# The fourth group's routing moved ahead of the first expert tiles in a language-model tower with eight experts

## The diff under test

DVE works the fourth group's GELU sum and second norm ahead of the third group's slots and the early counts. The second tile's weight copy moves behind those counts. The fourth group's choice moves ahead of tile 1's gating. Its slots move from after tile 2 to after tile 1, ahead of `early_table(1)`. PE splits `first(i)` in two so that the logits of group 3 stand between the halves for tile 1. Its positions follow `second(0)` and not `second(1)`, and `find_ends(1)` moves behind the transposes of tiles 0 to 2. ACT loads its Silu table ahead of the first tile's copy, and makes the second copy of group 3's rows right behind the gate of tile 1. POOL scatters group 3's rows ahead of the first two results. No work is added or left out.

```diff
--- before.py
+++ after.py
@@ -368,12 +368,9 @@
                                       ysb[i][:, :], None, bounds_check=bound, oob_is_err=False
                                       ).then_inc(s_ys, 16)
 
-            for g in range(NG - 1):
+            for g in range(NG):
                 scatter_rows(g)
-            scatter_result(0)
-            scatter_result(1)
-            scatter_rows(NG - 1)
-            for i in range(2, NTILES):
+            for i in range(NTILES):
                 scatter_result(i)
 
         @block.vector
@@ -782,11 +779,11 @@
             dve.wait_ge(s_table, 2)
             dve.wait_ge(s_w, 16 * NE)
             expert_weights(0)
-            expert_weights(1)
+            add_gelu(3)
+            norm("x3")
             find_slots(2)
             early_counts(1)
-            add_gelu(3)
-            norm("x3")
+            expert_weights(1)
 
             for i in range(NTILES):
                 if i + 2 < NTILES:
@@ -795,15 +792,16 @@
                     if i + 2 == FULL[1]:
                         dve.wait_ge(s_table, 6)
                     expert_weights(i + 2)
+                if i == 1:
+                    choose(3)
                 gated(i)
                 weigh(i)
                 if i == 0:
                     early_owners(1)
                 if i == 1:
+                    find_slots(3)
                     early_table(1)
-                    choose(3)
                 if i == 2:
-                    find_slots(3)
                     late_counts()
                 if i == 3:
                     late_owners()
@@ -948,12 +946,14 @@
                 act.wait_ge(s_gw, chunk_of(i) + 1)
                 a.activation(ysb[i][:, :], ps_o[sides(i)][:, 0:D], ACT.Identity, scale=gate_w[:, i:i + 1]).then_inc(s_oe, 1)
 
-            turn_copy(0)
             act.wait_ge(s_rowt, 1)
             a.activation(warm[:, :], row_t[:, 0:2], ACT.Silu)
+            turn_copy(0)
             turn_copy(1)
             for i in range(NTILES):
                 gate(i)
+                if i == 1:
+                    second_rows(3)
                 if i in CHUNKS:
                     router_gates(CHUNKS.index(i))
                 if i + 2 < NTILES:
@@ -963,8 +963,6 @@
                     copy_xnT(3)
                 if i >= 1:
                     keep(i - 1)
-                if i == 1:
-                    second_rows(3)
                 if i == 5:
                     token_gates()
                 if i == MIX_AT + 1:
@@ -1110,6 +1108,8 @@
                     pe.wait_ge(s_uT, NG)
                     pe.wait_ge(s_const, 1)
                 pe.wait_ge(s_seen, part + 2)
+                if part == 2:
+                    pe.wait_ge(s_table, 4)
                 te.matmul(ps_tab[0:NE, 0:1], seen[:, part + 2, :], ones_b[:, 0:1], start=True, stop=True).then_inc(s_cnt, 1)
 
             def find_ends(part):
@@ -1150,8 +1150,6 @@
             positions(2)
             count_rows(1)
             idle_products(3, ps_vs)
-            find_ends(1)
-            idle_products(1, ps_vs)
 
             def turn(i):
                 pe.wait_ge(s_xt[i], 16)
@@ -1161,7 +1159,7 @@
                     pe.wait_ge(s_te, i)
                 te.transpose(ps_t[:, 0:P], xt[:, i, 0:D], ident[:, :]).then_inc(s_tp, 1)
 
-            def first(i):
+            def first_gate(i):
                 pe.wait_ge(s_wb, i + 1)
                 pe.wait_ge(s_te, i + 1)
                 if i >= 2:
@@ -1172,6 +1170,8 @@
                     ins = te.matmul(ps_g[i % 2][:, c * P:(c + 1) * P], w1b[i % 4][:, c * P:(c + 1) * P],
                                     xT[i % 2][:, :], start=True, stop=True)
                 ins.then_inc(s_gate, 1)
+
+            def first_linear(i):
                 if bank_user(i) is None:
                     pe.wait_ge(s_gel, 2 * NG - 1)
                     if i > 0:
@@ -1182,6 +1182,10 @@
                     ins = te.matmul(ps_l[sides(i)][:, c * P:(c + 1) * P], w1b[i % 4][:, (2 + c) * P:(3 + c) * P],
                                     xT[i % 2][:, :], start=True, stop=True)
                 ins.then_inc(s_lin, 1)
+
+            def first(i):
+                first_gate(i)
+                first_linear(i)
 
             def second(i):
                 at = pe.value_load(tile_wi[0:1, i:i + 1], min_val=0, max_val=(NE - 1) * WE)
@@ -1226,22 +1230,24 @@
                 if i + 2 < NTILES:
                     turn(i + 2)
                 if i == 0:
+                    find_ends(1)
                     idle_products(2, ps_vs)
                 if i == 0:
                     turn_last_x()
-                if i + 1 < NTILES:
+                    first_gate(1)
+                    logits(3)
+                    first_linear(1)
+                    list_tiles(1)
+                elif i + 1 < NTILES:
                     first(i + 1)
-                if i == 0:
-                    list_tiles(1)
                 if i == FULL[0]:
                     pe.wait_ge(s_table, 4)
                 if i == FULL[1]:
                     pe.wait_ge(s_table, 6)
                 second(i)
                 if i == 0:
-                    logits(3)
+                    positions(3)
                 if i == 1:
-                    positions(3)
                     count_rows(2)
                 if i == 2:
                     find_ends(2)
```

## The computation

```python
h = take(W.T, x) + b + positions                      # 2048 tokens x 128
h = h + gelu(ssm(layernorm(h)))                       # diagonal recurrence, 64 complex states
xn = layernorm(h)
logits = xn @ router_w.T + router_b                   # 8 experts
topk_val, topk_idx = top_k(logits, 2)
weights = softmax(topk_val)
a = silu(xn @ fc1a[e].T + b1a) * (xn @ fc1b[e].T + b1b)   # hidden size 256
y = a @ fc2[e].T + b2
out = h + sum over the two chosen experts of weight * y
```

## Baseline

| | before |
|---|---|
| median of 3 runs (lowest to highest) | 194.18 us (192.03 to 196.55) |
| profiled execution, its own time | 194.18 us |
| profiled span | 192.4 us |
| PE busy | 128.4 us (67%) |
| DVE busy | 116.9 us (61%) |
| ACT busy | 73.3 us (38%) |
| POOL busy | 91.9 us (48%) |
| POOL, 32 row scatters | 32.8 us |
| POOL, 39 result scatters | 38.9 us (21.6 + 17.3) |

### Its profile

One profiled execution on the slowest core, in us unless ns is written; L12 is line 12 of the kernel. 1 busy time (PEld: TensorE's weight loads), 2 busy tenths in 40 slices (PEclk: granted clock), 3 DMA queues, 4 the chain that ended last, 5 costly groups with the idle time before them and its releaser, 6 DMA issues.

```text
span 192.4 us, 3534 instructions
## 1 busy us (share of the span) xinstructions
PE 128.4 (67%) x807; PEld 101.7 (53%) x807; DVE 116.9 (61%) x481; ACT 73.3 (38%) x236; POOL 91.9 (48%) x113
## 2 busy tenths in 40 slices
PE   0180019797879947769695249989996979779500
PEld 0020014554749616538584149989886969776100
DVE  2872176999799498674463135756646557554464
ACT  2110037317373131172431035566465756554000
POOL 5777850000078477087247824556564546456100
PEclk9999556999696996696759657999999999999655
DMA  4221130440043341242132213333210100110498
GB/s 132 70 56 55 47 118 4 160 144 23 0 131 120 93 156 45 55 97 71 35 84 80 69 41 100 100 84 95 72 47 23 35 29 29 41 43 13 125 281 248
DMA packets 15093, 15.65 MB, mean 81 GB/s; under 512 B 2995, under 2 KB 11701, under 8 KB 15074
## 3 DMA queue, kind: packets, MB, share of 16 engines
q1 hardware_dynamic: 11058, 9.43, 17.7%
q0 software_dynamic: 2784, 5.28, 8.5%
q10 hardware_dynamic: 1232, 0.72, 1.2%
HBM read 9.62 MB, written 6.27 MB: 83 GB/s over the span
## 4 chain that ended last, share of the span: by engine, by line
PE 44%; DVE 29%; issue 7%; another core or an unknown queue 5%; DMA 5%; ACT 4%; SPq 1%; DVEq 1%; POOL 1%; POOLq 0%; ACTq 0%
PE bank L1196 11%; PE bank L1172 10%; PE bank L1182 9%; PE bank L1162 4%; PE bank L1014 3%; DMA yres<-results 3%; DVE zst L587 2%; DVE stats L600 1%; DVE res L598 1%; DVE act_h L728 1%; DMA prm<-prm_in 1%; PE bank L1052 1%; DMA results<-ysb,dest 1%; DVE zin L584 1%
## 5 line engine op out<-in xcount | busy, mean ns | idle before, releaser
L356 POOL DMA_INDIRECT sorted_rows<-rows,slot x32 | 32.8, 1026 | 41.8 <-DVE slot L630 32.9
L728 DVE SCALAR_TENSOR_TENSOR act_h<-bank,w1b,sil 128x128 f32<-128x128 f32 x78 | 23.6, 344 | 27.0 <-ACT sil L929 9.3
L1196 PE MATMUL bank<-w_sb,act_h 128*128 x156 | 28.0, 306 | 10.6 <-ACT ysb L949 6.6
L1182 PE MATMUL bank<-xT,w1b 128*128 128x128 f32 x156 | 26.7, 298 | 6.0 <-DVE act_h L728 6.0
L367 POOL DMA_INDIRECT results<-ysb,dest x22 | 21.6, 983 | 17.9 <-issue 8.2
L1196 PEld LDWEIGHTS bank<-w_sb,act_h 128*128 128x128 f32 x156 | 22.5, 208 | 13.5 <-issue 13.1
L929 ACT ACTIVATE sil<-bank,w1b 128x128 f32<-128x128 f32 x78 | 24.6, 372 | 10.5 <-PE bank L1172 10.3
L367 POOL DMA_INDIRECT results<-ysb,xt x17 | 17.3, 1018 | 19.9 <-ACT ysb L949 18.3
L1182 PEld LDWEIGHTS bank<-xT,w1b 128*128 128x128 f32 x156 | 22.6, 209 | 6.7 <-DVE act_h L728 6.6
L1172 PE MATMUL bank<-xT,w1b 128*128 128x128 f32 x156 | 25.7, 291 | 0.0
L717 DVE COPY w1b<-w_sb 128x516 f32 x39 | 18.7, 479 | 11.5 <-issue 6.8
(11 more groups left out here) (236 smaller groups left out, 186.7 us busy)
## 6 DMA issues: line engine op xcount, KB each, us to landing
w_sb<-w_all SPq DMA_DIRECT2D x8, 386.0 KB
xt<-sorted_rows SPq DMA_DIRECT2D x39, 65.0 KB, 1.8
yres<-results SPq DMA_DIRECT2D x8, 256.0 KB, 4.9
sorted_rows<-pad SPq DMA_DIRECT2D x1, 520.0 KB, 4.5
sorted_rows<-rows,slot POOLq DMA_INDIRECT x32
out<-res SPq DMA_DIRECT2D x2, 256.0 KB, 4.1
results<-ysb,dest POOLq DMA_INDIRECT x22
results<-ysb,xt POOLq DMA_INDIRECT x17
```

The source lines that it names most:

```text
L356: gp.indirect_dma_start(sorted_rows[:, :], bass.IndirectOffsetOnAxis(ap=slot[:, k, t:t + 1], axis=0), rows[:, k, t, :], None).then_inc(s_s ...
L728: v.scalar_tensor_tensor(act_h[i % 2][:, q], ps_l[sides(i)][:, q], w1b[i % 4][:, 2 * HID + 2 + c:2 * HID + 3 + c], sil[i % 2][:, q], ALU.a ...
L1182: ins = te.matmul(ps_l[sides(i)][:, c * P:(c + 1) * P], w1b[i % 4][:, (2 + c) * P:(3 + c) * P], xT[i % 2][:, :], start=True, stop=True)
L1196: ins = te.matmul(ps_o[sides(i)][:, 0:D], act_h[i % 2][:, c * P:(c + 1) * P], w_sb[:, bass.ds(at + W1 + c * D, D)], start=(c == 0), stop=( ...
```

## On the chip

Slower: a run takes 2.4% more time than it did.

The changed kernel takes 197.59 us (median of 12 runs, 194.93 to 202.31), the kernel before 194.23 us on the same chip (12 runs, 190.64 to 198.46). The ratio is 1.0238, with a 95% interval of 1.0162 to 1.0314: slower, though the interval doesn't tell on which side of 2 per cent. Ratios here come from the undisturbed runs alone, the medians from all, and so the two don't divide exactly.

What follows compares the result with a forecast made beforehand. Between 79 and 113 us no single engine is full: DVE and PE pass short steps to each other, with idle stretches in ACT and DVE. Chain, table load and stall share give 194.2 - 1.8 - 0.5 - 0.5 = 191.4 us, range 186.0 to 196.5.

Steps and rivals of the forecast that it cites:

- Group 3's advance itself isn't on the path: POOL: group 3's row scatters come some 4 us sooner, which gains nothing, as no tile before 17 needs them.
- They end near 105, 4 us sooner: POOL: group 3's scatters follow almost directly on group 2's and end near 105 in place of 109.3 us.
- 1.76 us of the chain and 0.5 us of the table load reach the end: DVE's fourth-group GELU sum starts at 79.72, not 81.48 (1.76 us); ACT's table load ahead of the first copy gives about 0.5.
- 0 to 6 us of the 9.42 us stall come back: Idle ahead of the copy at 112.59: a share returns if it is contention with scatters, 0 to 6 us, likeliest 0.5.
- The other side: Group 2's later scatters and four results queued behind group 3's lengthen unnamed stalls by 3 us: 197.5 us; slower by over 2%: 0.17.
- its own 3 us: The slower case's size: the unnamed stalls are held 3 us longer by group 2's later scatters and the queued results.

## Review

### Why the prediction was wrong

**The main cause.** The change lets the fourth group's (group 3's) eight row scatters go on POOL ahead of the results of tiles 0 and 1, and this order makes all or most of the loss. The kernel before with that order, the later counting step on PE and the early table load took 195.28 us against 192.45 us, ratio 1.0218 (1.0131 to 1.0305), as much as the whole change, 1.0238 (1.0162 to 1.0314). The same with the earlier norm in place of that order took 192.04 us, ratio 0.9981 (0.9924 to 1.0037). With POOL's and DVE's order both put back the ratio was 0.9962 (0.9911 to 1.0012). With POOL's order alone put back it was 1.0088 (0.9989 to 1.0187): most of the loss gone, and up to 1.9 per cent for the rest of the change can't be excluded. The medians of all runs give smaller losses in the same order: 1.7 per cent for the change, 1.5 for POOL's order alone, 0.4 with POOL's order put back.

**How it costs.** While POOL scatters without a pause, at one scatter per 1.27 us, ACT and DVE come to stand before instructions whose inputs are ready. Before the change ACT copied out at 112.59 a transpose that was done at 103.84; in the changed kernel it gated tile 4 at 113.59 from a product that was done at 102.16. ACT goes on about 2 us after the run has ended: at 112.59 for a run that ended at 110.63 (before), at 113.59 for 111.65 (changed). The run was 10 scatters before: result 1, the 8 rows and result 2. With the rows first, results 0 and 1 wait and are scattered behind them, and the run is 11 scatters in the changed kernel and 12 with POOL's order alone. That the run brings the stall is shown: with the rows moved behind eight results, tiles 4 to 10 were gated 1.9 us apart with no stall, and stalls of 7.41 us on DVE and 6.51 us on ACT came when the rows ran.

How the longer run turns into lost time is in part read from single profiles and not measured by itself. From the first tile table to the gating of tile 5 it is 37.4 us before the change, 38.7 with the norm alone and 39.2 with both orders put back, which lose nothing; it is 40.2 with POOL's order alone and 41.6 with the choice put back, where the run has 12 scatters. But it is only 38.2 with the loads held and 38.6 with DVE's order put back, which both lose. In the changed kernel it is 39.4, and 2.2 of the 4.2 us that its profile lost from the first tile table on lie behind tile 5, with no stall to name; that profile ran 1.1 us above the kernel's median. Two simple accounts fail. It isn't that tile 4 is caught in the stall (gated at 107.51 before and at 114.08 after), since with POOL's order alone it got through at 102.84 and the loss was there. And it isn't the length of the longest stall, since ACT stood 11.41 us with both orders put back and nothing was lost. The granted clock isn't separated either: from 98 to 116 us it was 0.69 before, 0.59 in the changed kernel and 0.68 with POOL's order alone, so the low clock there isn't needed for a loss; from 116 to 135 us it was 0.96, 0.95 and 0.85.

**"Group 3's advance itself isn't on the path."** This step failed, and it is the main one: the prediction gave no price to sending group 3's rows sooner, because no tile before 17 needs them. That is true of the data, but it looked only at who waits for the rows and not at what else runs badly while they are scattered. When the rows were moved behind eight results, the stall went with them; the order that puts them first costs 2.2 per cent by itself.

**"They end near 105, 4 us sooner."** Missed. Group 3's rows began 1.53 us sooner (97.89 for 99.42) and ended at 107.76. The choice of group 3 itself stood for 3.96 us while group 2's rows were scattered, which now lay over it, so the slots came at 97 us and POOL idled 3.12 us.

**"1.76 us of the chain and 0.5 us of the table load reach the end."** Missed. The sum of group 3's GELU started as forecast (79.90), and ACT's gate of tile 1 came 6.39 us sooner, but DVE gated tile 1 at 95.31, 1.53 us later than before. The prediction had rightly seen that group 2's scatters would run later, ending near 94.5 (94.77), and had put no price on it; the lead was lost over that run, with ACT idle for 8.61 us up to 96.64. The same shows with the norm and the table load alone on the kernel before: group 2's run of scatters ended at 93.56 and not at 91.69, ACT stood for 8.36 us up to 95.17, and the ratio was 0.9981 (0.9924 to 1.0037), which is 1.5 us of gain at most. A gain ahead of a stall is lost when the stall's end is set by something else, here by POOL's run.

**"0 to 6 us of the 9.42 us stall come back."** Nothing came back. ACT went on at 113.59 in place of 112.59, and stood for 5.95 and 6.55 us in the place of the 9.42 us.

**The other side.** The strongest way to a slower kernel was named with 197.5 us, by longer stalls from group 2's later scatters and the results queued behind group 3's; the time came out at 197.59 us. The close match is in part luck: its own 3 us on 194.2 give 197.2, and no row sized the 3 us. Of its two halves only the second is shown: group 2's later scatters, together with the earlier norm that causes them, cost nothing (0.9981). It was given a chance of 0.17, and the range ended at 196.5 us. The rows argued for more: the stall of 9.42 us lay inside a run of scatters and ended behind it, and the change was sure to queue results behind that run, while the gains were only small terms with no proof that they reach the end.

The Trainium skill, in "Perfetto Trace Analysis", section "DMA Instruction — SWDGE (GPSIMD)", says that the profiled end of such an instruction is when its descriptors are made, and not when its data has moved. The trace agrees: with the loads held until group 3's rows had landed, the last row scatter ended at 105.73 + 0.97 = 106.70 us, and the first held load was issued at 108.23 us, 1.5 us later. So POOL's busy bars understate how long its transfers last, and a stall that ends 2 us behind the last bar can still belong to it. Whether the landing is what frees ACT was not tried.

### What to carry to other kernels

Data that nobody needs yet is not free to send early: ask what its transfers do to the engines that work meanwhile, and what gets queued behind them. Where a profile puts an idle time down to something unnamed, see which queue is busy in all such stretches and ends just ahead of each; a change that lengthens that queue's run is then a risk of the stall's size, whatever the data dependences say. Short work that is made to wait behind a long burst on an engine that runs in order makes the burst longer; here that order lost 2.2 per cent. Putting more results ahead isn't a cure either: with eight of them ahead of the rows the kernel lost 2.6 per cent (1.0111 to 1.0418).

### What the runs showed of the hardware

- ACT and DVE stood for 4 to 11 us before instructions whose inputs, where followed, were long done, during runs of eight or more indirect scatters from POOL (1.27 us apart): 9.42 us before the change, 10.06 us with POOL's order alone, 11.41 us with both orders put back.
- ACT's last wait over group 3's run ended 1.8 to 2.1 us behind the run in nine of the eleven profiles. With both orders put back it was 1.08 us, and with the choice put back ACT went on at 114.28, 0.27 us ahead of the end at 114.55.
- It needs more than a run of scatters: in the kernel before, group 1's eight scatters, from 66.23 to 76.69 us, left only 0.51 us of unnamed idle on DVE, before `tile_ri` at 76.36. Row loads from SP aren't needed: with them held back, the stalls of 4.45 and 6.00 us stayed. What it is stays open.
- Group 2's run of eight scatters had waits over it too: 3.73 us on ACT up to 93.28 before the change, and 8.61 and 8.36 us in the changed kernel and with the norm alone, where the run ended 3.1 and 1.9 us later.
- Executions of one kernel differ by 4 per cent (190.64 to 198.46 us before), so that single profiles place a loss but don't size it.
